# Second attention: score matmuls on strips of 32 rows, two heads side by side

**Profiler page.** How to read it: one execution, slowest core, us unless ns; L and a number is a source line. 1 busy time by engine, 2 the same in 40 slices (tenths; PEclk the granted TensorE clock), 3 DMA queues, 4 the chain that set the end, 5 groups by cost and what they waited for, 6 DMA issues and landing times.

```text
span 384.2 us, 8433 instructions; the slowest of 8 cores (382.4 to 384.2 us)
## 1 busy us (share of the span) xinstructions
PE 360.0 (94%) x2908; PEld 206.4 (54%) x2908; DVE 263.3 (69%) x736; ACT 280.7 (73%) x638; POOL 207.1 (54%) x316
## 2 busy tenths in 40 slices
PE   7978999999999999998977999999999899999995
PEld 7445666656667666665544343333334236666663
DVE  3786666766665865666598978878887415666666
ACT  1578999999897999998645766876785766555562
POOL 5588878888898686786460546020000004656551
PEclk9999999999999999999999999999999999999999
DMA  4745554556343443330000000000000000001000
GB/s 81 256 97 139 140 131 114 121 113 132 95 105 91 103 92 84 82 83 4 0 2 2 0 2 0 3 0 2 1 0 3 0 2 2 1 2 30 0 2 27
DMA packets 15257, 20.56 MB, mean 54 GB/s; under 512 B 2800, under 2 KB 9200, under 8 KB 15216
## 3 DMA queue, kind: packets, MB, share of 16 engines
q1 hardware_dynamic: 15072, 19.78, 21.7%
q10 hardware_dynamic: 144, 0.26, 0.5%
HBM read 7.71 MB, written 0.52 MB: 21 GB/s over the span
## 4 chain that ended last, share of the span: by engine, by line
PE 65%; DVE 19%; ACT 6%; issue 4%; DMA 3%; POOL 2%; SPq 1%; DVEq 0%; ACTq 0%
PE psum L1137 11%; PE psum L873 7%; PE psum L1689 6%; DVE at_neg_max L1899 6%; PE psum L842 6%; PE psum L1148 5%; PE psum L1663 5%; PE psum L861 5%; PE psum L808 5%; PE psum L1676 4%; DVE psum L1036 4%; PE psum L822 3%; ACT at_prob L952 2%; DVE at_halves L1024 2%; ACT at_probT L1850 2%
## 5 line engine op out<-in xcount | busy, mean ns | idle before, releaser
L1899 DVE TENSOR_REDUCE at_neg_max<-psum 128x1 f32<-128x512 f32 x128 | 83.5, 685 | 16.9 <-PE psum L1663 16.6
L1036 DVE CUSTOM_DVE_ANT_0 psum<-psum,causal 128x512 f32<-128x512 f32 (+3 forms) x128 | 59.0, 523 | 33.5 <-PE psum L842 33.5
L1850 ACT ACTIVATE at_probT<-psum 128x1024 f32<-128x1024 f32 x64 | 62.7, 1022 | 25.4 <-PE psum L1676 25.1
L1050 POOL TENSOR_SCALAR at_prob<-at_prob,at_inv_total 128x128 f32<-128x128 f32 (+1 forms) x124 | 63.6, 531 | 30.3 <-DVE at_inv_total L1043 30.3
L952 ACT ACTIVATE at_prob<-psum,at_neg_max 128x512 f32<-128x512 f32 (+3 forms) x128 | 66.9, 547 | 10.9 <-DVE at_neg_max L1036 10.9
L1204 POOL TENSOR_TENSOR hidden_lo<-product,hidden_hi 128x512 f16<-128x512 f32 x33 | 37.6, 1157 | 39.1 <-ACT hidden_hi L1193 38.8
L1663 PE MATMUL psum<-keys,qT 128*128 128x512 f16 x128 | 45.0, 383 | 4.5 <-DVE at_neg_max L1899 3.3
L963 ACT ACTIVATE at_probT<-psum 128x512 f32<-128x512 f32 (+3 forms) x128 | 45.7, 456 | 0.5
L861 PE MATMUL psum<-ident,at_prob 128*128 128x128 f32 x320 | 41.4, 276 | 2.3 <-POOL at_prob L1050 1.9
L842 PE MATMUL psum<-at_key,at_query 128*128 128x128 f16 (+7 forms) x256 | 40.9, 299 | 1.1 <-DMA at_key<-at_halves 0.8
L1676 PE MATMUL psum<-at_qmT,keys 128*128 128x512 f16 x128 | 37.8, 380 | 2.6 <-ACT at_qmT L1817 2.5
(11 more groups left out here) (247 smaller groups left out, 794.2 us busy)
## 6 DMA issues: line engine op xcount, KB each, us to landing
at_key<-at_halves SPq DMA_DIRECT2D x60, 128.0 KB, 2.4
at_query<-at_halves SPq DMA_DIRECT2D x60, 64.0 KB, 2.0
loaded_moe<-in_moe SPq DMA_DIRECT2D x4, 512.0 KB, 4.5
loaded_moe_down<-in_moe_down SPq DMA_DIRECT2D x2, 512.0 KB, 5.0
keys<-in_keys SPq DMA_DIRECT2D x4, 256.0 KB, 3.7
loaded_qk<-in_qk SPq DMA_DIRECT2D x3, 256.0 KB, 9.1
loaded_v<-in_v SPq DMA_DIRECT2D x1, 512.0 KB, 4.7
loaded_w<-in_w SPq DMA_DIRECT2D x1, 512.0 KB, 7.9
```

The costliest lines, as they stand in the source:

```text
L1036: op = dve.tensor_tensor_reduce(out=self.place[i], in0=self.place[i], in1=mask, scale=-1.0, scalar=-MASKED, op0=ALU.add, op1=ALU.min, accu ...
L1050: op = eng.tensor_scalar(prob, prob, self.inv_total[j][:, i:i + 1], 1.0, ALU.mult, ALU.mult)
L1850: act.activation(self.probT[group % 2][:, s, 2 * half:2 * half + 2, :].rearrange("p k t -> p (k t)"), self.s_bank[half], ACT.Exp, scale=RO ...
L1899: dve.tensor_reduce(self.neg_max[group % 2][:, t, s:s + 1], self.max_bank[n % 2], AX_X, ALU.max, negate=True).then_inc(self.max_done, 1)
```

**Timings so far.**

| what | value |
|---|---|
| median of 3 runs | 386.43 us |
| the profiled execution, its own time | 386.24 us |
| its span (slowest core, 4) | 384.2 us |
| TensorE matmul busy | 360.0 us (94%) |
| ScalarE busy | 280.7 us (73%) |
| VectorE busy | 263.3 us (69%) |
| GpSimd busy | 207.1 us (54%) |
| granted TensorE clock, mean of a core | 0.996 to 1.000 |
| score matmuls for the exponentials, first and last start | 195.2 and 309.3 us |

**Reference program.**

```python
x = x + attention0(layernorm(x)) + ffn0(layernorm(x))      # 16 heads, 128 -> 64 per head
xn = layernorm(x)
q = rotate((xn @ Wq.T) in 16 heads of 8)                   # [B, 16, 512, 8]
k_pos = cos + rotate_half(1) * sin                         # [512, 8], the same for every head
sim = einsum('bhid,jd->bhij', q, k_pos) * 8 ** -0.5
out = einsum('bhij,bhjd->bhid', softmax(sim), v) @ Wo.T + bo
x = x + out + experts(xn)                                  # 8 experts, top 2
```

**Change tried.** The first group of heads stays as it is. From the second group on a score matmul reads only the 32 rows of its head's strip in `keys` and in `qmT`. The two matmuls of a step are no longer two key blocks of one head but the same key block of two neighbouring heads; over the two steps of a pair of heads the same eight blocks are made. Each exponential writes to the two heads' places in `probT`. ScalarE's copy of the second pair of strips no longer waits for the first pair's scores of its own group.

```diff
+    def blocks(self, group, s, half):
+
+        if group == 0:
+            return [(s, 2 * half + n) for n in range(2)]
+        return [(s // 2 * 2 + n, s % 2 * 2 + half) for n in range(2)]
+
     def scores(self, pe, group, s, half):
...
-        for n in range(2):
-            key = 2 * half + n
-            mm = pe.matmul(self.s_bank[half][:, n * SEQ:(n + 1) * SEQ], self.c.keys[:, s, 1, key * P:(key + 1) * P],
-                           self.qmT[group % 2][:, :], start=True, stop=True)
+        for n, (head, key) in enumerate(self.blocks(group, s, half)):
+            rows = slice(head * STRIP, (head + 1) * STRIP)
+            mm = pe.matmul(self.s_bank[half][:, n * SEQ:(n + 1) * SEQ], self.c.keys[rows, head, 1, key * P:(key + 1) * P],
+                           self.qmT[group % 2][rows, :], start=True, stop=True)
         mm.then_inc(self.scored, 1)
...
     def take_pair(self, act, group, pair):
         rows = self.pair_rows(group, pair)
 
-        wait(act, self.scored, 2 * GH * group + GH if pair else 2 * GH * (group - 1))
+        wait(act, self.scored, 2 * GH * (group - 1))
...
     def exponentials(self, act, group, s, half):
...
-        act.activation(self.probT[group % 2][:, s, 2 * half:2 * half + 2, :].rearrange("p k t -> p (k t)"),
-                       self.s_bank[half], ACT.Exp, scale=ROT_SCALE).then_inc(self.exp_done, 1)
+        (head, key), (last, _) = self.blocks(group, s, half)
+        probT = self.probT[group % 2]
+        out = probT[:, head, key:key + 2, :] if head == last else probT[:, head:last + 1, key, :]
+        act.activation(out, self.s_bank[half].rearrange("p (n t) -> p n t", n=2), ACT.Exp, scale=ROT_SCALE
+                       ).then_inc(self.exp_done, 1)
```

**After the run.** The edit cost 1.3% of the run time.

| kernel | median | ratio to the kernel before |
|---|---|---|
| before (4 runs) | 386.22 us (385.88 to 386.69) | |
| changed (4 runs) | 392.18 us (389.41 to 419.4) | 1.0131 [1.0107, 1.0156] |

The change makes the kernel about 5 us slower; 381.6 us had been forecast. The profiled execution took 389.41 us, its slowest core 387.5 us.

The account below looks back on a forecast made before the run. The prediction took TensorE as fullest from 209 to about 297 us, with VectorE's maxima limiting the gain. Of 12 us saved on TensorE, 4.8 us was to reach the end, giving 381.6 us, range 378.6 to 385.2 us.

Parts of the forecast that it names:

- The gain that was forecast, 4.8 us: Steady part of the score stage: 0.4 us saved per two heads, for 12 such pairs of steps.
- TensorE is the fullest engine of the stage, and two strips of rows side by side run together: From 254 to 268 us TensorE is busy 13.46 of 14 us; neighbouring 32-row strips should overlap as column strips do.
- A pair takes 0.22 us in place of 0.43, and 56 pairs give TensorE 12 us back: Score matmuls of groups 1 to 7: overlap cuts each pair from 0.43 to about 0.22 us, 12 us in all.
- VectorE lets 4.8 of the 12 us reach the end: Steady part: VectorE's maxima, 2.7 us per head with two banks, make TensorE wait, so only 4.8 us is gained.
- The first group of heads stays as it is: Score matmuls: only the 56 pairs of groups 1 to 7 are counted; the first group has no term.
- The way to the slower side: Strips don't overlap and 112 narrow matmuls each show some 50 ns of weight load: 5 us more, 392 us; slower 0.06.

**Why the prediction was wrong.**

The main cause of the outcome: the score matmuls of the first group of heads, which the change also cuts to 32 rows, bring TensorE from 2.4 to 1.2 GHz for a time on some of the cores, and the slowest core sets the time. With these 16 matmuls of a core back on 128 rows and all else as changed, the kernel took 386.32 us, the same as before (386.06 us on that chip, ratio 0.9994 [0.9973, 1.0014]); with these 16 alone on 32 rows and all else as before, it took 393.16 us (1.0178 [1.0147, 1.0210]). The gain that was forecast, 4.8 us, did not come either. The first of these two kernels, with groups 1 to 7 on strips and the first untouched, is the one that the prediction added up, and on cores at full clock its stage, from the first to the last start of the score matmuls for the exponentials, is 113.0 us against 114.1 before: 1.1 us less.

Point by point:

- *TensorE is the fullest engine of the stage, and two strips of rows side by side run together.* Right. The pair of score matmuls is 0.39 us long in the trace after, as long as one alone, and with the matmuls for the maxima on strips too a matmul on another strip starts 0.01 us after its neighbour. The Trainium skill describes this in "TensorE: Matmul & The Clock Gate", Part 3 on packing small matmuls: concurrent row strips, started about 4 ns apart. The traces agree as far as their 0.01 us can show it.
- *A pair takes 0.22 us in place of 0.43, and 56 pairs give TensorE 12 us back.* This is the step that failed first. It priced the pair and not its neighbours. Each pair stands between matmuls on 128 rows, and each change between 128 and 32 rows, a change of tiling, stops TensorE for 0.105 us: from one matmul for a maximum, over a pair of scores, to the next maximum it is 0.64 us before and after. What the overlap gives (0.215 us) the two changes take (0.21 us). The trace before had a hint of it: the value product on 32 columns starts 0.31 us after a matmul that needs 0.21. With the first and the last group of heads on 128 rows, so that the clock was kept and 48 pairs stood side by side, the kernel took 385.61 us against 386.06 (ratio 0.9992 [0.9975, 1.0009]), and the stage 113.5 us against 114.1.
- *VectorE lets 4.8 of the 12 us reach the end.* Too much as well. With the maxima on strips too, so that most changes were gone, the stage at full clock took 111.8 us, against 113.0 us without that step and 114.1 us in the kernel before: 2.3 us in all. That VectorE would hold TensorE up was right: TensorE waited 5.6 us for VectorE's maxima there between 209 and 300 us, against 0.5 us in the kernel before.
- *The first group of heads stays as it is.* This was a misreading of the diff. The order is unchanged there, but the slice of rows is not under the condition. Since the first group was taken to be untouched, the place where the time was lost was not looked at.
- *The way to the slower side: strips that don't overlap, and weight loads that show, 392 us.* The time came out there, at 392.18 us, but by another mechanism, so the match is chance: the strips overlap, no weight load shows where a matmul on another strip starts 0.01 us after its neighbour, and the clock was not in the sum at all. (The sum itself, 112 times 50 ns, is 5.6 us and gives 392; the 5 us beside it is short. No row gave the 50 ns.) On the profiled execution cores at full clock end at 382.5 to 383.5 us, those that fell at up to 387.5 us.

Two things could be meant by "narrow matmuls cost the clock": the rows in use, or the short stops that come with each change of tiling. With 64 rows in the first group and all else as before, and so with the same stops, the kernel took 387.87 us (1.0029 [1.0016, 1.0042]), where 32 rows had given 393.16 (1.0178). With the stops added by matmuls of 8 columns and the scores on all 128 rows it took 387.21 us (1.0007 [0.9991, 1.0022]), at full clock on every core. On cores at full clock the stage took 114.6 to 114.8 us in all three. So it is the rows in use, as far as two chips can be compared: the two later kernels ran on another chip than the one with 32 rows, each beside the kernel before. The fall near 310 us is of the same kind but was tested only together with the first group: with both groups on 128 rows no core fell there, with the last group alone back on strips one core in the profile did (0.84 and 0.82 from 305 to 315 us).

What stays open: why some cores fall and others with the same program do not, and whether the wait ahead of the first scores (1.45 us) has a part in it. The falls of the changed kernel from 195 us and near 310 us came behind waits of 1.45 and 0.89 us, and in its profile the narrow matmuls of the groups in the middle cost no clock, but no run took a wait away. The whole change lost less (1.0131) than the first group's part alone (1.0178), some 1.8 us. The stage at full clock accounts for 1.1 us of that (113.6 against 114.7 us); the rest may be chance.

**What to carry to other kernels.**

Before a matmul is put on a strip of the array, look at what stands before and behind it: a pair of strips that overlaps saves one matmul's 0.215 us, each change of tiling costs 0.105 us, so a lone pair between full matmuls gains nothing, and a gain needs several on strips in a row and a next engine that has time left. Matmuls on few rows keep TensorE busy in the profile but can cost it its clock. Full rows padded with zeros kept it here: the kernel before held 1.00 through this stage with three quarters of the rows zero. Look first at the places where TensorE has just waited, since that is where most of the falls of the changed kernel came. And read the slowest core beside a core at full clock, since their difference says at once whether a change moved work or clock.

**What the runs showed of the hardware.**

- The granted clock answered to the rows in use, not only to TensorE's busy time. With the maxima and the scores on 32 rows a core stood at 0.50 for some 30 us, from 225 to 240 us of it while busy for 5.00 of every 5.00 us. The Trainium skill, in "TensorE: Matmul & The Clock Gate", Part 1, says that the clock follows how busy TensorE has been recently; by these runs busy time as the profile shows it is not enough to keep it.
- Sixteen matmuls on a quarter of the rows, 3.4 us of work at 0.215 us each, cost 7 us of the kernel (393.16 against 386.06 us); the same sixteen on half of the rows cost 0.8 us (387.87 against 387.05 us, on another chip).
- A change of tiling costs about 0.105 us, whether from 128 rows to 32 or 64 rows or back. The first matmul on strips of 32 columns is late by as much (0.31 us behind a matmul of 0.21); whether by the same cause was not tested apart.
